# The order of TensorE's instructions in a fused decoder layer: norm ratios of the fifth group ahead of the fourth group's attention products, output blocks between turned keys and attention products

### What does this kernel compute?

```python
bc = jnp.einsum('bti,oi->bto', value, W_bc).reshape(Bsz, Tlen, H, 4, N)
bc = bc / (jnp.sqrt(jnp.sum(bc * bc, axis=-1, keepdims=True)) + EPS)
Bz, Bx, Cz, Cx = (bc[..., 0, :], bc[..., 1, :], bc[..., 2, :], bc[..., 3, :])
...
def step(carry, inp):
    z, s = carry
    u_t, dt_t, k_t, Bz_t, Bx_t, Cz_t, Cx_t = inp
    dtE = dt_t[:, :, None, None]
    S = 1.0 / (1.0 + dt_t[..., None] * k_t[..., None] + (dt_t * dt_t)[..., None] * A)
    z = S[..., None] * (z - dtE * A[None, :, :, None] * s + dtE * (Bz_t[..., None] * u_t[:, :, None, :]))
    s = s + dtE * z + dtE * (Bx_t[..., None] * u_t[:, :, None, :])
    y = jnp.einsum('bhn,bhnd->bhd', Cz_t, z) + jnp.einsum('bhn,bhnd->bhd', Cx_t, s)
    return ((z, s), y)
```

### Which lines change?

Three moves in TensorE's order, and nothing else. The four half casts of group 4's norm ratios come ahead of `attend(3)`, in the order in which they were. The first two output blocks of the first half come behind `kt_and_cast(6)`, and the other two come behind `kt(7)` and the next pass's head products, ahead of `attend(7)`.

```diff
                         if g == UG - 1:
                             norm_sums(7)
+                            for half in range(2):
+                                rn_cast(4, BZ, half)
+                                rn_cast(4, CX, half)
                         attend(g)
                         chunk_inputs(g)
...
                     u_blocks(0)
 
-                    rn_cast(4, BZ, 0)
-                    rn_cast(4, CX, 0)
-                    rn_cast(4, BZ, 1)
-                    rn_cast(4, CX, 1)
                     kt(4, 0)
                     channel_cast(("fb", 1), 0)
...
                     attend(5)
                     chunk_inputs(5)
+
+                    kt_and_cast(6)
                     outputs(0, 0)
                     outputs(0, 1)
-
-                    kt_and_cast(6)
                     attend(6)
                     chunk_inputs(6)
-                    outputs(0, 2)
-                    outputs(0, 3)
 
                     kt(7, 0)
                     kt(7, 1)
                     head_product(pe, a_at, 0)
                     head_product(pe, a_at, 1)
+                    outputs(0, 2)
+                    outputs(0, 3)
                     attend(7)
```

### What does the profiler show before the change?

One profiled execution on the slowest core, in us unless ns is written; L12 is line 12 of the kernel. 1 busy time (PEld: TensorE's weight loads), 2 busy tenths in 40 slices (PEclk: granted clock), 3 DMA queues, 4 the chain that ended last, 5 costly groups with the idle time before them and its releaser, 6 DMA issues. The chain is left out here.

```text
span 1498.7 us, 40774 instructions
## 1 busy us (share of the span) xinstructions
PE 1148.8 (77%) x18088; PEld 675.0 (45%) x18088; DVE 972.1 (65%) x2038; ACT 573.1 (38%) x1122; POOL 44.6 (3%) x119
## 2 busy tenths in 40 slices
PE   1979967759497887776869797876886979777685
PEld 0334545545243554554524354464552445446453
DVE  6795465637787647663968743756496865375468
ACT  3542424442254343353235333334424533333531
POOL 0000000010000000001000000000100000000010
PEclk6786956669788885667977787566697769757688
DMA  2200000020110100002010000000202100000200
GB/s 74 66 28 16 25 8 3 3 92 1 46 29 28 31 17 2 4 3 91 1 60 29 30 17 16 2 4 3 90 1 61 41 16 17 16 3 4 92 1 7
DMA packets 15904, 40.31 MB, mean 27 GB/s; under 512 B 3393, under 2 KB 8962, under 8 KB 14690
## 3 DMA queue, kind: packets, MB, share of 16 engines
q1 hardware_dynamic: 15714, 37.56, 7.6%
HBM read 36.50 MB, written 1.05 MB: 25 GB/s over the span
## 5 line engine op out<-in xcount | busy, mean ns | idle before, releaser
L765 PE MATMUL bank<-NT,kappa_sb 32*32 32x32 f32 x8192 | 131.4, 228 | 45.1 <-issue 44.0
L665 PE MATMUL bank<-vP,wbc_sb 128*128 128x512 f32 x256 | 154.1, 686 | 2.1 <-ACT coef L932 2.1
L765 PEld LDWEIGHTS bank<-NT,kappa_sb 32*32 32x32 f32 x8192 | 123.3, 144 | 70.9 <-issue 58.3
L666 PE MATMUL bank<-vP,wbc_sb 128*128 128x512 f32 x256 | 144.8, 650 | 0.0
L741 PE MATMUL bank<-eye_sb,kappa_sb 128*32 128x128 f32 x2048 | 97.7, 350 | 43.8 <-DVE kappa_sb L1252 37.6
L741 PEld LDWEIGHTS bank<-eye_sb,kappa_sb 128*32 128x32 f32 x2048 | 76.2, 156 | 79.3 <-DVE kappa_sb L1252 42.9
L1482 ACT ACTIVATE room<-bank,coef 128x512 f32<-128x512 f32 x68 | 46.7, 687 | 132.6 <-PE bank L1410 132.5
L1438 PEld LDWEIGHTS bank<-coef,room 128*128 128x128 f32 x480 | 67.9, 208 | 58.5 <-DVE room L1542 34.8
L1438 PE MATMUL bank<-coef,room 128*128 128x128 f32 x480 | 70.1, 295 | 27.9 <-DVE room L1542 27.9
L700 PE MATMUL bank<-rn,rn_pick_sb 32*128 32x256 f32 x256 | 76.7, 577 | 16.8 <-DVE rn L1175 15.7
L1141 DVE TENSOR_TENSOR prod<-NT,coef 128x512 f32<-128x512 f32 x124 | 85.5, 690 | 2.2
(11 more groups left out here) (230 smaller groups left out, 2026.3 us busy)
## 6 DMA issues: line engine op xcount, KB each, us to landing
wbc_sb<-in_Wbc SPq DMA_DIRECT2D x32, 512.0 KB, 3.7
NT<-in_fc1T SPq DMA_DIRECT2D x4, 2176.0 KB, 9.9
NT<-in_fc2T SPq DMA_DIRECT2D x4, 1088.0 KB, 5.1
vP<-in_xT SPq DMA_DIRECT2D x9, 256.0 KB, 2.8
xres<-in_x SPq DMA_DIRECT2D x4, 256.0 KB, 3.6
out_x<-room SPq DMA_DIRECT2D x4, 256.0 KB, 2.3
raw_sb<-in_heads SPq DMA_DIRECT2D x1, 512.0 KB
rn_pick_sb<-in_rn_pick SPq DMA_DIRECT2D x1, 512.0 KB
```

Of the source, the lines that this page charges most:

```text
L665: pe.matmul(o[:, :], wbc_sb[:, slot, c, 0, :], vP[:, 0, :], start=True, stop=False)
L666: pe.matmul(o[:, :], wbc_sb[:, slot, c, 1, :], vP[:, 1, :], start=False, stop=True).then_inc(a_full, 1)
L765: last = pe.matmul(o[r, ch * L:ch * L + L], kappa[r, :], q[r, :], start=(j == 0), stop=(j == 1))
```

### How fast was the old version?

| | |
|---|---|
| median of 3 runs | 1502.47 us (1493.97 to 1508.44) |
| profiled execution, its own time | 1500.8 us |
| its span | 1498.7 us |
| TensorE matmuls busy | 1148.8 us (77%) |
| VectorE busy | 972.1 us (65%) |
| ScalarE busy | 573.1 us (38%) |
| granted TensorE clock, mean | 0.747 |

### What was expected?

TensorE's fixed order was taken to set the pace, so vanished waits count: 3.4 us won less 0.3 lost, about 3.1 us a pass, 12 us in four passes, giving 1490 us, range 1478 to 1502.

### Did it help?

New time over old: 1.0089, so slower.

The kernel after took 1514.98 us (median of 17 runs, 1506.2 to 1525.72); the kernel before, run beside it, took 1501.38 us (17 runs). The ratio is 1.0089, with an interval of 1.0063 to 1.0116: slower by 13.4 us by this ratio, or 3.3 us in each of the four passes. The profiled span went from 1498.7 to 1506.7 us, 8.0 us more. Medians here are of all executions, while ratios and intervals leave out slow ones (over 1.5% above the fastest of the same kernel), so a ratio need not be the quotient of the medians beside it.

What follows compares the result with a forecast made beforehand.

Steps and rivals of the forecast that it cites:

- even swap of two waits: At output block 2: the 2.10 us wait goes, but head products wait about as long for turned keys.
- The waits counted as won: After chunk inputs 5 and before kt(6, 0): TensorE's waits of 1.94 and 1.46 us vanish, 3.4 us won.
- The first move: Early casts hold TensorE about 5.0 us ahead of attend(3); the 4.70 us wait at kt(4, 0) goes: 0.3 us lost.
- The way it could end slower: Early casts' 5.0 us stand on top: 4.7 us a pass lost against 1.9 won, 1514 us; over 1% slower, chance 0.08.

### Why was the prediction wrong?

**The main cause.** The forecast was 1490 us, 12 us faster; measured were 1514.98 us, 13.4 us slower. The loss comes from the third move, the output blocks put between the head products and `attend(7)`: that move alone made the kernel 15 us slower (ratio 1.0101, interval 1.0068 to 1.0134), and its trace shows as much between the ends of chunk inputs 6 and 7, 21.30 us a pass instead of 17.66. Two things make up that loss. The gaps called issue in blocks 2, 3 and `attend(7)`, in which TensorE was out of instructions, grew from 2.2 to 4.1 us a pass; and turned keys and head products took 2.1 us more, the head products at a granted clock of 0.50 to 0.58 instead of 1.00. With all three moves the gaps are the larger part: 5.0 us instead of 2.2, against 1.4 us more for turned keys and head products.

Instructions run out in these gaps because TensorE's matmuls are so small: dense attention products need 15 to 16 ns for a pair of weight load and matmul, but 128 pairs, one packet of the instruction queue, arrive only every 3.4 to 4.1 us, 27 to 32 ns a pair. Leaving 128 pairs out of each of `attend(6)` and `attend(7)` shortened them by 3.94 and 4.09 us, a packet's time and not the 1.9 us of their execution; that is the evidence that the bound in these bursts is the packets.

**The step that failed.** The prediction priced the third move as an even swap of two waits, 2.10 us for spread states against about as much for turned keys, and put what the new place does to all the rest at nothing. The swap was right (1.97 us measured). The rest was not nothing: with this move alone blocks 2 and 3 took 4.27 us instead of 3.13, `attend(7)` 7.13 instead of 6.61, turned keys 3.65 instead of 3.19, and the head products 3.59 instead of 1.98.

**The waits counted as won.** For the second move, output blocks 0 and 1 behind `kt_and_cast(6)`, the prediction counted 1.94 us for spread states and 1.46 us called issue, "less if the 1.46 us reappears elsewhere". The time does not refute this: that move alone was 6 to 18 us faster (ratio 0.9922, 0.9882 to 0.9962), and 3.4 us a pass would be 13.6 us. The trace shows that part of it came back. The 1.46 us was no wait of its own kind but one of a row of gaps, 256 instructions from one to the next, each at the end of a burst that had used up its packet; and the waits for ScalarE lay where packets went on arriving. With this move alone `attend(6)` started 3.3 us earlier, as forecast, and was then 1.8 us longer, 1.6 us of it in its gaps; 1.8 us a pass were left at the end of chunk inputs 6, and 1.6 us with all three moves.

**Why the place matters.** Ahead of the blocks stand `kt(7)`, an idle wait and the head products, few and slow instructions, and for 9.4 us no packet came (with all three moves about 10 us). I read this as a store that was full, so that nothing could be fetched; no run measures the store itself. Behind it, output blocks, `attend(7)` and chunk inputs 7 are 512 pairs in one burst, four packets, and the gaps there end 1.3 to 1.5 us after a packet has landed. With the blocks ahead of the head products instead, packets came every 3.75 to 5 us without a hole, and the kernel was as fast as before (ratio 0.9988, 0.9964 to 1.0011). Its stretch took 16.94 us, 4.4 us less than with the third move alone; 2.0 us of that are the wait for turned keys, which now falls under the blocks, 1.3 us are gaps and 0.5 us the head products.

**What the clock costs.** In the kernel after, the head products had a granted clock of 1.00 in one pass (1.95 us), and 0.52 and 0.54 in two others (3.70 and 3.59 us). From the end of chunk inputs 6 to that of 7, that one pass took 20.54 us and these two 22.16 and 22.41. So the lower clock costs, with 1.6 to 1.9 us, about what the head products take longer at it, and without it the stretch is still 2.9 us longer than the 17.66 us before. Why the clock stood at one level or the other is open: in all four passes of that kernel the head products followed turned keys at about the lower level (0.50 to 0.55) and an idle time of 2.0 to 2.2 us.

**The block of instructions.** Between two gaps lie 256 instructions, and a packet has 16,384 bytes; the page of the kernel before counts 146 such packets for 36,176 matmuls and weight loads, 248 for each. The Trainium skill, "Runtime: NRT & Kernel Launch", section "Instruction fetch mechanics", describes refills of 16 KiB, 256 instructions, with the next block fetched while the current one runs, and calls the cost of a block's boundary mostly hidden. The traces agree on the block and differ on the cost: in the stretches shown, with such small matmuls, a boundary costs 0.7 to 2.0 us, and the measurement decides.

**The first move.** The forecast was 0.3 us a pass lost, or 2 us either way. It lost 0.88 us up to `kt(4, 0)`, in a stretch that scatters by 0.6 us between kernels of the same order: the wait of 4.70 us for keys became one of 5.03 us for ratios, as forecast, and the casts, which had run in part within the waits of the u blocks for ScalarE, now took their 2.5 us in full ahead of `attend(3)`. With this move alone the ratio was 1.0044 (1.0012 to 1.0076), 2 to 11 us; the 3.5 us of the trace lie in that.

**The way it could end slower.** The prediction named 1514 us, by 4.7 us a pass lost on the first move. The time came by chance: the cause did not come, for that move cost 0.88 us a pass, a fifth of what was named.

**The sum by the trace.** 0.9 us lost by the first move, 1.6 us won between chunk inputs 5 and 6 (17.66 instead of 19.24), 4.0 us lost between chunk inputs 6 and 7 (21.62 instead of 17.66): 3.3 us a pass, 13 us in four passes, against 13.4 measured; what lies between `kt(4, 0)` and chunk inputs 5, in an order that was not changed, was 0.3 us shorter in this execution. The two profiled executions differ by 8.0 us only, so some 4 us were shorter elsewhere in the passes. The ratios of the three moves by themselves, 1.0044, 0.9922 and 1.0101, multiply to 1.0066, at the lower end of the interval of the whole change, 1.0063 to 1.0116.

### What carries over to other kernels?

Where an engine's idle time is called issue and comes back after the same number of instructions, count instructions, not waits: in such a stretch a wait taken away is won only as far as the packets keep up, and leaving instructions out paid, here, twice what their execution takes. In these runs slow work and waits did best between the bursts of small matmuls, one at each, not together ahead of the longest burst. When a block of work is moved, price all that stands ahead of it and behind it in its new place, the clock included, not only the waits at its two ends.

### What did the runs show of the hardware that was not expected?

Small matmuls outrun their own instructions: in the third pass 128 pairs of the attention products took 1.9 to 2.0 us to execute and 3.4 to 4.1 us to arrive, and a gap ended 1.3 to 1.5 us after the packet had landed. The clock of the same four head products, in the same order behind the same idle time, was 1.00 in one pass of the kernel after and 0.52 in the next. And with the blocks ahead of the head products, dense output blocks did not always bring the higher clock to the head products right behind them: these blocks had a gap of 1.2 to 1.7 us in them, and the head products took 1.98 us in one pass and 3.1 to 3.7 us in the other three.
